# Packed rows in the second gather pass of a four-layer graph network, with the packing moved into the set-up

## The chip, the core and the metric

One core of a Trainium2 chip runs the whole program. The metric is the device time of one execution in microseconds (us); the time before is the median of three runs, 4724.46 us (4723.17 to 4725.53). The profile is one execution recorded by the hardware profiler. Its engines are called PE (TensorE), DVE (VectorE), ACT (ScalarE), POOL (GpSimd) and SP (SyncE, which here issues DMAs and relays semaphores).

## The reference

There are 6250 nodes with 256 features and 106250 edges sorted by their destination, the last of which for each node is a loop to itself. Four layers follow one another, each with a normalisation ahead and a residual behind it:

```python
edge_index = stack([src, dst])
h = relu(layernorm(x)); x = x + L0(h, weight, bias, edge_index, edge_weight)   # hyperbolic layer
h = relu(layernorm(x)); x = x + L1(h, edge_index, W, b, mag_w, mag_b, attn_w)  # softmax over incoming edges
h = relu(layernorm(x)); x = x + L2(h, edge_index, W, a)                        # exp(-leaky_relu) weights, elu
h = relu(layernorm(x)); x = x + L3(h, src, dst, w_neigh, w_self, b_self)       # plain mean
# L1 in its core:
scores = h[src] @ a_s + h[tgt] @ a_t
mx = maximum(segment_max(scores, tgt), -1e9)
ex = exp(scores - mx[tgt]); se = segment_sum(ex, tgt)
agg = segment_sum(h[src] * (ex / (se[tgt] + 1e-10))[:, None], tgt)
```

Each layer thus gathers a row of a table for each edge and adds it up, with a weight, by destination. The loops to itself are an entry of their own in the edge list; from the second layer on the kernel handles them apart.

## The kernel before

**Blocks, steps, rows.** The nodes form 49 blocks of 128. The edge list is cut into rows of 128 edges (`words`, then `src_tab` and `dst_tab`, one column a row). A step is one row for one block: a row that two blocks share makes two steps, so 782 rows (`LT`) make 830 steps (`S_REAL`). In a step one indirect DMA of POOL fetches 128 table rows of 259 numbers into a slot of a ring in `X`, ACT scales a one-hot of the destinations by the edges' weights, PE multiplies the one-hot with the slot into PSUM, and DVE adds the product to the block's sum in `A` (`add_sum`). In the table's rows, 256 numbers are features, and `AUX`, `AUX2`, `AUX3` hold scalars such as a score.

**Four passes.** The first (`gathers_layer0`, line 587) takes 832 steps with a ring of 48 slots. The second (`gathers(0)`, line 597, `softmax_sums`, index q = 0) gathers once for each of the 830 steps into a ring of 40 slots; the slot of a step is known ahead (`ring[:, k, :]`). The third and fourth (`gathers_of_rows`, line 609, q = 1 and 2) gather only the 782 packed rows: a row that two steps share is fetched once, and PE, ACT and SP read from tables which slot a step uses (`slot_row`), which batch of five rows must have landed (`need_row`), and after which step a batch is free (`end_row`). SP relays landings and frees (`rows_relayed`), since these counts sit in its registers.

**Where the packing is made.** While the second pass runs, DVE builds these tables in 21 of its 42 groups of 20 steps: `row_tables(0..8)` and `pack_rows(9..20)`, called at step 5 of a group. They work on 128 x 830 numbers in the last part of `X` and end in `row_src`, the list of source nodes of the packed rows, which lies over `w_tab`.

**A group in the second pass.** DVE waits for the next group's 20 rows and copies their scores in one instruction (`best_scores`, line 1841, at step 6 of the group before), PE turns them, DVE scans for running maxima (`row_maxima`, `row_links`, `group_maxima`, steps 8, 10, 12), and at step 14 `softmax_exponents` writes the peaks into column `AUX3` of the 20 slots and hands the differences to ACT, whose exponentials scale the next group's one-hots. At a group's start DVE loads 20 block numbers into registers (`blocks_at`) ahead of line 1886.

**Set-up.** DVE makes the edge words while it takes the statistics of x (`first_stats`, `fields`, `move`, lines 1253 to 1295); PE turns words into columns; ACT normalises x, and SP stores the table of the first pass in seven parts. POOL starts to gather when the last part is stored. DVE then makes the number of each step's block (`block_row`) on one partition, moves the weights (line 1365) and starts the first pass.

**Between passes** SP brings x back from DRAM into `X` in seven parts as ring slots come free (`x_back`, `part_back`). All order is written out by hand with semaphores; each engine runs its own list of instructions.

Of the kernel before, what the change touches and what calls it, by code (L numbers as in the profile page):

```python
# [54 lines left out]
X_LATE = (3, 4, 5)  # L55
# [17 lines left out]
RINGS = SLOTS // BATCH  # L73
LB = -(-LT // BATCH)
LAST_ROWS = LT - (LB - 1) * BATCH
BLOCK_BITS = (NB - 1).bit_length()
BLOCK_TOP = 25
assert BLOCK_BITS == 6 and P < LB <= 2 * P and SLOTS % BATCH == 0
# [12 lines left out]
def gnn_program(nc, x, src, dst, edge_weight, w0, bias0, w1, b1, mag_w, mag_b, attn_w, w2, a2,  # L91
                w_neigh, w_self, b_self, out):
    with ExitStack() as ctx:
# [21 lines left out]
        block_tab = misc[64:65, 0:S].bitcast(I32)  # L115
# [16 lines left out]
        slot_row = misc[0:1, 0:S].bitcast(I32)  # L132
        needs = S_REAL // BATCH
        need_row = misc[32:33, D + P:D + P + 2 * needs].bitcast(I32)
        end_row = misc[96:97, 0:4 * P].bitcast(I32)
        assert D + P + 2 * needs <= S
# [8 lines left out]
        ecols = sb("ecols", [P, 18, RING])  # L145
# [9 lines left out]
        blocks_dram = nc.dram_tensor("blocks_dram", [1, S], I32, kind="Internal").ap()  # L155
        ends_dram = nc.dram_tensor("ends_dram", [P, 4], I32, kind="Internal").ap()
# [25 lines left out]
        ring = x_flat[:, 0:SLOTS * W].rearrange("p (k w) -> p k w", k=SLOTS)  # L182
        run_max = x_flat[0:GR, SLOTS * W:SLOTS * W + P]
        back_max = x_flat[0:GR, SLOTS * W + P:SLOTS * W + 2 * P]
        assert SLOTS * W + 2 * P <= NB * D
# [16 lines left out]
        pack_blk_i = row_src[:, 0:S_REAL]  # L202
        pack_a, pack_b = (x_flat[:, NB * D - n * S_REAL:NB * D - (n - 1) * S_REAL] for n in (2, 1))
        pack_a_i, pack_b_i = pack_a.bitcast(I32), pack_b.bitcast(I32)
        assert 2 * S_REAL <= UN * D and SLOTS * W + 2 * P <= (NB - UN) * D
        row_limit, row_ends, row_ends_i = coef[:, 0, 0:2], coef[:, 0, 2:4], coef[:, 0, 4:8].bitcast(I32)
# [35 lines left out]
        assert 10 * GR + 11 + NG <= 18 * RING  # L242
# [38 lines left out]
        last_dst = g_flat[:, o:o + EC]  # L281
        assert o + EC <= RING * W
        wraw = onehot[:, :, :].rearrange("p k e -> p (k e)").rearrange("p (n c d) -> p n c d", n=4, c=2)
        iota_i = plain_flat[:, 8 * P:10 * P].bitcast(I32)
        part_i = plain_flat[:, 10 * P:10 * P + 2].bitcast(I32)
        words_tab, field_tab = same_tab[:, :].bitcast(I32), w_tab[:, :].bitcast(I32)
        words_tab_f = same_tab[:, :]
        block_row = misc[0:1, 0:S].bitcast(I32)
# [12 lines left out]
        def slots_at(engine, first, n):  # L301

            return nc.values_load_multi_w_load_instructions(
                slot_row[0:1, first:first + n], engines=(engine,), min_val=0, max_val=SLOTS - 1,
                skip_runtime_bounds_check_because="a row's number less a multiple of SLOTS")[1]

        def needs_at(engine, q, first, n):

            at = (q - 1) * needs + first
            return nc.values_load_multi_w_load_instructions(  # L310
                need_row[0:1, at:at + n], engines=(engine,), min_val=(q - 1) * LB + 1, max_val=q * LB)[1]

        def ends_at_batch(q, first, n):

            if first < P < first + n:
                return [*ends_at_batch(q, first, P - first), *ends_at_batch(q, P, first + n - P)]
            at = first % P * 4 + (q - 1) * 2 + first // P
            return nc.values_load_multi_w_load_instructions(
                end_row[0:1, at:at + 4 * n - 3:4], engines=(mybir.EngineType.SP,), min_val=SLOTS + base(q) + 1,
                max_val=SLOTS + base(q) + S_REAL)[1]  # L320
# [4 lines left out]

        def batch_turns(j):

            return sum(i * SLOTS + j * BATCH < S_REAL for i in range(TURNS))
# [42 lines left out]
        def landed(eng, s):  # L371

            f = s // LAND
            eng.wait_ge(sem(f"batch0_{f % (SLOTS0 // LAND)}"), 16 * LAND * (f // (SLOTS0 // LAND) + 1))

        def batch_in(eng, q, i, j, ahead=0):

            eng.wait_ge(sem(f"batch_in{j}"), 16 * BATCH * (q * batch_turns(j) + i + ahead + 1))
# [5 lines left out]
        def row_batch_in(eng, q, n):  # L384

            j = n % RINGS
            before = BATCH * batch_turns(j) + (q - 1) * sum(rows_in_batch(m) for m in range(j, LB, RINGS))
            eng.wait_ge(sem(f"batch_in{j}"), 16 * (before + BATCH * (n // RINGS) + rows_in_batch(n)))

# [17 lines left out]
        def _(sp):  # L407
# [17 lines left out]
            sp.dma_start(bias_s, b_self.rearrange("(p d) -> p d", p=1)).then_inc(sem("weights_in"), 16)  # L425
# [11 lines left out]
            for c in range(OUTER):  # L437
# [5 lines left out]
                store_part(c)  # L443
            sp.wait_ge(sem("rows_kept"), 1)
# [4 lines left out]
            def steps_out():  # L449
# [5 lines left out]
                sp.dma_start(blocks_dram, block_tab).then_inc(sem("steps_out"), 16)  # L455
# [10 lines left out]
            def x_back(q):  # L466
                sp.wait_ge(sem("x_kept"), 16 * OUTER * (q + 1))
                for c in (OUTER - 1, *range(OUTER - 1)):
                    if c + 1 < OUTER:
                        slots = min(SLOTS, -(-(c + 1) * UN * D // W))  # L470
                        sp.wait_ge(sem("used"), base(q + 1) + min(slots if c + 2 < OUTER else SLOTS, S_REAL - S + SLOTS))
                    part_back(c)

            def last_row(c):

                low, high = c * UN * D // W, min(SLOTS - 1, -(-(c + 1) * UN * D // W) - 1)
                return max(r for r in range(LT - SLOTS, LT) if low <= r % SLOTS <= high)

            def rows_relayed(q):

                behind, frees = (BATCH, LB) if q == 1 else (1, LB - RINGS)
                for n in range(LB + behind):
                    if n < LB:
                        row_batch_in(sp, q, n)
                        sp.sem_inc(sem("rows_landed"), 1)  # L485
# [8 lines left out]
                    if q == 1:  # L494
                        for c in range(OUTER - 1):
# [13 lines left out]
            sp.wait_ge(sem("used"), SLOTS + S0)  # L509
            sp.wait_ge(sem("x_padded"), 2)  # L510
# [15 lines left out]
            sp.wait_ge(sem("steps_out"), 16 * (EC + 2))  # L526
            sp.wait_ge(sem("row_tables"), 1)
            sp.dma_start(pack_blk_i, blocks_dram[:, 0:S_REAL].to_broadcast([P, S_REAL])).then_inc(sem("steps_out"), 16)
            sp.wait_ge(sem("row_tables"), 2)
            sp.dma_start(ends_dram, row_ends_i).then_inc(sem("steps_out"), 16)  # L530
            sp.wait_ge(sem("steps_out"), 16 * (EC + 4))
            sp.dma_start(end_row, ends_dram.rearrange("(o p) j -> o (p j)", o=1)).then_inc(sem("steps_out"), 16)
            sp.wait_ge(sem("row_tables"), 4)
            x_back(0)
# [8 lines left out]
            sp.wait_ge(sem("steps_out"), 16 * (EC + 5))  # L543
            sp.wait_ge(sem("x_kept"), 16 * OUTER * 2)
            part_back(OUTER - 1)
# [22 lines left out]
        def _(pool):  # L568
# [12 lines left out]
            pool.tensor_copy(iota_node[:, :], iota_i).then_inc(sem("numbers_made"), 1)  # L581

            def gathers_layer0():
                for s in range(S0):
                    if s % LAND == 0 and s >= SLOTS0:
# [3 lines left out]
                                            ).then_inc(sem(f"batch0_{s // LAND % (SLOTS0 // LAND)}"), 16)  # L589

            def gathers(q):
                pool.wait_ge(sem("x_kept"), 16 * OUTER * (q + 1))
                for s in range(S_REAL):
                    if s % BATCH == 0:

# [1698 lines left out]
```

## Time and profile before

| | us |
|---|---|
| median of three runs | 4724.46 |
| span of the profiled execution, first to last instruction | 4721.5 |
| median less span, what lies around it | 2.96 |
| PE busy | 3108.5 (66%) |
| DVE busy | 3193.8 (68%) |
| ACT busy | 1879.8 (40%) |
| POOL busy | 3072.0 (65%) |

The page gives no time of its own for the profiled execution beside this span. Busy shares are means over all passes. POOL's gathers count as busy while their descriptors are written; the 0.3 us between two gathers are not. The page's chain of work that ended last is followed back only to about 2490 us, the end of the second pass, and consists there of POOL's gathers (29% of the span) and "issue" (10%); for what lies before one has to look at waits.

### The profile page before, as it was taken

The page shows a single profiled execution, that of the slowest core. Times are in us where ns is not written, and L with a number is a line of the kernel's source. Part 1 is how long each engine was busy: PE and PEld are TensorE (multiplying, and loading weights), DVE is VectorE, ACT ScalarE, POOL GpSimd, SP SyncE. Part 2 cuts the span into 40 slices and gives each one's busy share as a digit, 9 for nine tenths or more (in the row PEclk, how much of TensorE's full clock was granted, in tenths as well). Part 3 has the DMA queues.
Part 4 walks back from the last instruction along what each step waited for, and adds up shares of the span by engine and source line. Part 5 has one row for each costly group of instructions (what it writes and reads, how often), then busy time and mean ns, then how long its engine had stood idle before and what let it go on. Part 6 is the DMA issues. An engine that isn't in the chain of part 4 may idle for free. (4 is left out here: it accounts for less than half of the span.)

```text
span 4721.5 us, 61078 instructions
## 1 busy us (share of the span) xinstructions
PE 3108.5 (66%) x11120; PEld 2118.3 (45%) x11120; DVE 3193.8 (68%) x10170; ACT 1879.8 (40%) x5041; POOL 3072.0 (65%) x3241
## 2 busy tenths in 40 slices
PE   2888888887554566666665476666665666666665
PEld 1566566665432333333334244444443544444443
DVE  8999999998874666666668455555557545454545
ACT  5555555556772333333335544444447300000000
POOL 2777777774007777777760677777772377777775
PEclk6999999998776777777777788888887888787877
DMA  5545445542134433433334555454554544444434
GB/s 176 139 134 133 132 132 134 133 131 71 55 108 112 106 105 105 114 107 107 107 104 138 133 138 135 134 135 133 133 137 120 163 114 115 113 109 115 114 107 138
DMA packets 286380, 574.92 MB, mean 122 GB/s; under 512 B 61827, under 2 KB 169343, under 8 KB 286018
## 3 DMA queue, kind: packets, MB, share of 16 engines
q0 software_dynamic: 154848, 428.00, 34.2%
q1 hardware_dynamic: 98832, 107.71, 7.3%
q10 hardware_dynamic: 32338, 35.30, 2.6%
q8 instruction: 116, 1.90, 0.2%
q14 instruction: 246, 2.02, 0.1%
HBM read 518.68 MB, written 52.10 MB: 121 GB/s over the span
## 5 line engine op out<-in xcount | busy, mean ns | idle before, releaser
L609 POOL DMA_INDIRECT X<-table,w_tab x1564 | 1481.9, 948 | 751.7 <-issue 473.7
L730 PE MATMUL psum<-X,onehot 128*128 x3320 | 1101.3, 479 | 631.0 <-ACT onehot L887 240.7
L730 PEld LDWEIGHTS psum<-X,onehot 128*128 128x128 f32 x3320 | 714.6, 233 | 937.5 <-issue 811.7
L1429 DVE SCALAR_TENSOR_TENSOR A<-A,psum 128x259 f32 x1660 | 702.3, 423 | 631.3 <-PE psum L730 512.5
L597 POOL DMA_INDIRECT X<-table,src_tab x830 | 790.0, 952 | 490.9 <-DMA table<-H 238.4
L587 POOL DMA_INDIRECT X<-table,src_tab x832 | 793.6, 954 | 328.7 <-issue 235.2
L887 ACT ACTIVATE onehot<-G,zero_col,ecols 128x128 f32<-128x128 bf16 x1660 | 687.4, 481 | 649.3 <-PE psum L739 423.6
L1429 DVE SCALAR_TENSOR_TENSOR A<-A,same_tab,psum 128x259 f32 x1620 | 775.1, 478 | 115.6 <-PE psum L739 14.9
L748 PE MATMUL psum<-H,G 128*128 x1664 | 565.8, 427 | 192.5 <-DVE G L1519 182.0
L739 PE MATMUL psum<-X,onehot 128*128 128x259 f32 x1660 | 613.8, 507 | 114.5 <-DVE A L1429 90.1
L717 PE MATMUL psum<-X,onehot 128*128 128x259 f32 x1664 | 542.1, 412 | 14.6 <-ACT onehot L887 14.6
L739 PEld LDWEIGHTS psum<-X,onehot 128*128 128x128 f32 x1660 | 365.4, 245 | 259.1 <-ACT onehot L887 164.7
L748 PEld LDWEIGHTS psum<-H,G 128*128 128x128 f32 x1664 | 305.5, 205 | 357.9 <-issue 322.4
L887 ACT ACTIVATE onehot<-onehot,zero_col,coef 128x128 f32<-128x128 bf16 x832 | 347.3, 481 | 107.1 <-DVE coef L1562 95.7
L1220 ACT COPY onehot<-psum 128x256 f32<-128x256 f32 x49 | 18.2, 372 | 911.8 <-PE psum L703 911.8
L717 PEld LDWEIGHTS psum<-X,onehot 128*128 128x128 f32 x1664 | 340.2, 206 | 82.7 <-ACT onehot L887 29.0
L1519 DVE SCALAR_TENSOR_TENSOR G<-psum,X 128x257 f32<-128x257 f32 x832 | 346.0, 417 | 32.3 <-DMA X<-table,src_tab 28.9
L1414 DVE TENSOR_TENSOR G<-psum,dst_tab 128x1280 bf16<-128x1280 f32 x168 | 249.4, 1486 | 38.7 <-ACT onehot L887 38.6
L887 ACT ACTIVATE ecols<-ecols,zero_col 128x20 f32<-128x20 f32 (+2 forms) x178 | 49.9, 302 | 500.0 <-DVE ecols L1879 285.4
L1526 DVE TENSOR_SCALAR onehot<-iota_b,dst_tab 128x128 bf16<-128x128 bf16 x832 | 217.3, 261 | 0.0
L777 PE MATMUL psum<-ident,ecols 128*20 128x128 f32 x42 | 16.1, 383 | 283.3 <-DVE ecols L1841 283.3
L966 ACT COPY ecols<-X 128x1 f32 x830 | 95.3, 191 | 263.6 <-SPq L485 261.2
(424 smaller groups left out, 3226.5 us busy)
## 6 DMA issues: line engine op xcount, KB each, us to landing
plain<-rows_dram ACTq DMA_DIRECT2D x168, 160.0 KB, 3.2
plain<-rows_dram SPq DMA_DIRECT2D x104, 256.0 KB
X<-table,src_tab POOLq DMA_INDIRECT x1662, 2.8
X<-table,w_tab POOLq DMA_INDIRECT x1564, 2.8
table<-H SPq DMA_DIRECT2D x21, 906.5 KB, 5.9
x_dram<-X SPq DMA_DIRECT2D x21, 896.0 KB, 4.1
X<-x_dram SPq DMA_DIRECT2D x14, 896.0 KB, 5.4
table<-A SPq DMA_DIRECT2D x7, 906.5 KB, 7.2
```

The costliest lines, as they stand in the source:

```text
L587: pool.indirect_dma_start(ring0[:, s % SLOTS0, :], None, table, bass.IndirectOffsetOnAxis(src_tab[:, s:s + 1], 0)).then_inc(sem(f"batch0_{ ...
L597: pool.indirect_dma_start(ring[:, s % SLOTS, :], None, table, bass.IndirectOffsetOnAxis(src_tab[:, s:s + 1], 0)).then_inc(sem(f"batch_in{s ...
L609: pool.indirect_dma_start(ring[:, r % SLOTS, :], None, table, bass.IndirectOffsetOnAxis(row_src[:, r:r + 1], 0)).then_inc(sem(f"batch_in{r ...
L717: pe.matmul(psum[:, s % ACC_BANKS, 0:W], hots0[:, s % HOTS0, :], ring0[:, s % SLOTS0, :], start=True, stop=True).then_inc(sem("used"), 1)
L730: pe.matmul(psum[:, k % ACC_BANKS, 0:W], hots[:, k % HOTS, :], blk(ring, slot[k % GR], 0, W), start=True, stop=True).then_inc(sem("used"), 1)
L739: pe.matmul(psum[:, k % ACC_BANKS, 0:W], hots[:, k % HOTS, :], ring[:, k, :], start=True, stop=True).then_inc(sem("used"), 1)
L748: pe.matmul(psum[:, 4 + s % 4, 0:D + 1], oht[:, s // B0 % 2, s % B0, :], blk(H, at, 0, D + 1), start=True, stop=True).then_inc(sem("own_ro ...
L887: return act.activation(out_, in_, f, **kw)
L1414: return tt(out_, numbers.rearrange("p (o n) -> p o n", o=1).to_broadcast([P, n, P]), dst_tab[:, bass.ds(first, n)].rearrange("p (s o) -> ...
L1429: stt(total, total, same, psum[:, t % ACC_BANKS, 0:W], ALU.mult, ALU.add).then_inc(sem("sum_added"), 1)
L1519: stt(junk0[:, q, k % 2, at:at + D + 1], psum[:, 4 + s % 4, 0:D + 1], 1.0, ring0[:, s % SLOTS0, 0:D + 1], ALU.mult, ALU.mult, accum_out=en ...
L1526: ts(equal0[:, s % GR0, :], iota_b[:, :], dst_tab[:, s:s + 1], None, ALU.is_equal).then_inc(sem("equal_0"), 1)
```

## The change

The second pass gathers the 782 packed rows too, and one function serves all three packed passes. The ring has 45 slots. The packing moves to the set-up: POOL makes one-hots of where each list row's columns go, PE multiplies the edge words with them (each sum has one non-zero term), the result goes by way of DRAM into `row_src`, and the step tables are made from the block numbers of each row's first and last edge. In the second pass DVE copies the scores one slot at a time, the chain of maxima moves from steps 6 to 14 to steps 10 to 17, and the peaks no longer overwrite column `AUX3`: ACT adds each step's peak to its slot, since two steps can share one. All 21 packing calls leave the second pass. The diff, cut to its core:

```diff
-X_LATE = (3, 4, 5)
+X_LATE = (3, 4, 5, 6)
-RINGS = SLOTS // BATCH
+RING_SLOTS = 45
+RINGS = RING_SLOTS // BATCH
+REACH = P + NB - 1
+SCORES_AT = 11
...
-                behind, frees = (BATCH, LB) if q == 1 else (1, LB - RINGS)
+                behind, frees = ((7, LB), (BATCH, LB), (1, LB - RINGS))[q]
...
+            sp.wait_ge(sem("rows_tabled"), 2)
+            sp.dma_start(bias_s, b_self.rearrange("(p d) -> p d", p=1)).then_inc(sem("weights_in"), 16)
+            sp.wait_ge(sem("packed_kept"), 1)
+            sp.dma_start(packed_dram, packed_rows).then_inc(sem("packed_moved"), 16)
...
-            x_back(0)
+            sp.wait_ge(sem("x_kept"), 16 * OUTER)
+            rows_relayed(0)
+            sp.wait_ge(sem("maxima_t"), NG)
+            part_back(OUTER - 1)
...
+            pool.wait_ge(sem("to_rows"), 2)
+            pool.wait_ge(sem("normed_first"), 2 * UN)
+            for c in range(EC):
+                pool.tensor_scalar(to_row_a[:, c, :], reach_row, to_a[:, c:c + 1], None, ALU.is_equal)
+                ins = pool.tensor_scalar(to_row_b[:, c, :], reach_row, to_b[:, c:c + 1], None, ALU.is_equal)
+            ins.then_inc(sem("row_hots"), 1)
...
+            pool.wait_ge(sem("rows_packed"), 1)
             pool.wait_ge(sem("src_kept"), 1)
             pool.wait_ge(sem("table_stored"), 16 * OUTER)
             gathers_layer0()
-            pool.wait_ge(sem("used"), SLOTS + S0)
-            pool.iota(row_src[:, 0:S], [[1, S]], base=0, channel_multiplier=0).then_inc(sem("numbers_made"), 1)
-            pool.wait_ge(sem("table_stored"), 16 * OUTER * 2)
-            gathers(0)
-            for q in (1, 2):
+            pool.wait_ge(sem("packed_moved"), 32)
+            for q in (0, 1, 2):
                 pool.wait_ge(sem("table_stored"), 16 * OUTER * (q + 2))
                 gathers_of_rows(q)
...
+            pe.wait_ge(sem("row_hots"), 1)
+            pe.wait_ge(sem("words_moved"), 2)
+            for w in range(EC):
+                a, z = 0, min(P, LT - w * P)
+                out_ = psum[:, 4 + w // 4, w % 4 * P:w % 4 * P + P]
+                more, far = w + 1 < EC, NB - 1
+                pe.matmul(out_[:, 0:z], placed[:, w, P:2 * P], to_row_a[:, w, far:far + z], start=True, stop=False)
+                ins = pe.matmul(out_[:, 0:min(z, P - 1)], placed[:, w, 0:P], to_row_b[:, w, far + 1:far + 1 + min(z, P - 1)],
+                                start=False, stop=not more)
...
+            def add_peak(s, slot):
+                if s:
+                    act.wait_ge(sem("peak_in"), s)
+                cell = blk(ring, slot[s % GR], AUX3, AUX3 + 1)
+                act.activation(cell, peaks_g[s // GR % 2][:, s % GR:s % GR + 1], ACT.Identity, bias=cell).then_inc(sem("peak_in"), 1)
...
+                            if q == 0 and k == 0:
+                                act.wait_ge(sem("used"), SLOTS + base(0) + s)
+                                add_peak(s, slots_now)
+                            if q == 0 and k + 1 < GR and s + 1 < S_REAL:
+                                add_peak(s + 1, slots_now)
                             weigh(q, i, h * GR + k)
...
+            def edges_placed():
+                dve.wait_ge(sem("weights_turned"), 1)
+                chain(ts(placed.bitcast(I32), words, (1 << SRC_BITS) - 1, None, ALU.bitwise_and))
+                chain(stt(placed, words_f, ARRIVED, placed.bitcast(I32), ALU.is_lt, ALU.mult))
+                dve.sem_inc(sem("words_moved"), 1)
...
             first_stats(6)
+            edges_placed()
             first_rstd(6)
...
-            def best_scores(i, h):
-                ring_in(0, i, h)
-                dve.tensor_copy(cand, ring[:, h % 2 * GR:h % 2 * GR + GR, AUX2]).then_inc(sem("scores"), 1)
+            def copy_own_scores(i, h):
+                first = i * SLOTS + h * GR
+                n = min(GR, S_REAL - first)
+                need = needs_at(mybir.EngineType.DVE, (first + n) // BATCH - 1, 1)[0]
+                slot = slots_at(mybir.EngineType.DVE, first, n)
+                dve.wait_ge(sem("rows_landed0"), need)
+                for k in range(n):
+                    ins = dve.tensor_copy(own_scores[h % 2][:, k:k + 1], blk(ring, slot[k], AUX2, AUX2 + 1))
+                ins.then_inc(sem("scores"), 1)
...
-                dve.tensor_copy(ring[:, h % 2 * GR:h % 2 * GR + GR, AUX3], psum[:, 7, 0:GR])
+                stt(peaks_g[h % 2], dst_tab[:, g * GR:g * GR + GR], float(P), psum[:, 7, 0:GR], ALU.is_lt, ALU.mult)
...
-                            if k == 5:
-                                row_tables(i * 2 + h)
-                                pack_rows(i * 2 + h)
-                            if k == 6:
-                                best_scores(i, h + 1)
-                            if k == 14:
+                            if k == SCORES_AT - 1:
+                                copy_own_scores(i, h + 1)
+                            if k == SCORES_AT + 6:
                                 softmax_exponents(i, h + 1)
```

In the set-up DVE also computes each list row's first and last block in `fields` (five small instructions), fills one-hots and three columns of numbers for the step tables (`step_tables`, `packed_kept`) and, between two of the weight moves, writes the turned tables (`steps_kept`); the five instructions that made `block_row` go.

## Rows read from the trace of the kernel before

**Rows 1.** POOL's instructions by line and shape: busy us, mean ns, idle before, releasers.

```profile
L609 POOL DMA_INDIRECT X<-table,w_tab x1564 | 1481.9, 948 | 751.7 <-issue 473.7 <-DMA table<-H 144.8 <-DMA table<-A 130.3
L597 POOL DMA_INDIRECT X<-table,src_tab x830 | 790.0, 952 | 490.9 <-DMA table<-H 238.4 <-issue 224.8 <-PE psum L739 27.7
```

**Rows 2.** POOL's waits, whole span: us in total, times, longest us.

```profile
POOL X L609 <- SPq L493: 3.0, 7, 0.8
```

**Rows 3.** Busy time by stage, second and third pass: each engine's us and count.

```profile
1420.00:2463.00 1043.00, 624.58 (x1934) 383.92 (x1934) 667.81 (x1741) 359.04 (x890) 789.95 (x830) 0.74 0.40 108
2607.00:3587.00 980.00, 635.04 (x2423) 406.76 (x2424) 533.24 (x1235) 460.71 (x1729) 741.06 (x782) 0.84 0.50 135
```

**Rows 4.** DVE's waits from 1460 to 2430 us, second pass.

```profile
DVE ecols L1841 <- DMA X<-table,src_tab: 202.8, 39, 10.7
DVE ecols L1886 <- issue: 36.3, 38, 1.3
```

**Rows 5.** Timeline of DVE, second pass: start us, us, what, idle before.

```profile
2276.92 0.18 DVE L1841 COPY ecols<-X 128x20 f32<-128x20 f32 x1 [5.89 <-DMA X<-table,src_tab]
...
2284.40 0.18 DVE L1879 TENSOR_TENSOR ecols<-X,psum 128x20 f32<-128x20 f32 x1
...
2289.69 0.16 DVE L1886 SCALAR_TENSOR_TENSOR ecols<-psum,ecols 128x1 f32<-128x1 f32 x1 [0.94 <-issue]
...
2301.89 0.18 DVE L1841 COPY ecols<-X 128x20 f32<-128x20 f32 x1 [5.86 <-DMA X<-table,src_tab]
...
2451.86 0.18 DVE L1841 COPY ecols<-X 128x20 f32<-128x20 f32 x1 [5.76 <-DMA X<-table,src_tab]
...
2486.15 5.50 DVE L1429 SCALAR_TENSOR_TENSOR A<-A,same_tab,psum 128x259 f32 x9
```

**Rows 6.** Timeline of POOL: single gathers of the first and second pass.

```profile
81.97 1.13 POOL L587 DMA_INDIRECT X<-table,src_tab  x1 [75.51 <-DMA table<-H]
...
144.83 0.95 POOL L587 DMA_INDIRECT X<-table,src_tab  x1 [0.30 <-issue]
...
1419.96 0.95 POOL L597 DMA_INDIRECT X<-table,src_tab  x1 [238.44 <-DMA table<-H]
...
1744.61 1.72 POOL L597 DMA_INDIRECT X<-table,src_tab  x1 [0.30 <-issue]
...
1951.54 0.95 POOL L597 DMA_INDIRECT X<-table,src_tab  x1 [0.30 <-issue]
...
2461.50 0.95 POOL L597 DMA_INDIRECT X<-table,src_tab  x1 [0.30 <-issue]
```

**Rows 7.** Timeline of ACT, second pass, and its one-column copies in the third.

```profile
1934.63 0.49 ACT L887 ACTIVATE ecols<-ecols,zero_col 128x20 f32<-128x20 f32 x2 [5.62 <-DVE ecols L1879]
1935.03 5.88 ACT L887 ACTIVATE onehot<-G,zero_col,ecols 128x128 f32<-128x128 bf16 x14
...
2637.74 1.93 ACT L966 COPY ecols<-X 128x1 f32 x20
```

**Rows 8.** Timeline of DVE, second pass: beside two gathers of POOL.

```profile
1744.48 1.02 DVE L2062 SCALAR_TENSOR_TENSOR X<-X 128x830 int32<-128x830 int32 x1
...
1951.94 0.18 DVE L1841 COPY ecols<-X 128x20 f32<-128x20 f32 x1 [3.63 <-DMA X<-table,src_tab]
```

**Rows 9.** Timeline of DVE and PE, set-up and start of the first pass.

```profile
14.42 1.09 DVE L1279 SCALAR_TENSOR_TENSOR A<-G,A 128x896 int32<-128x896 int32 x1
...
54.24 3.25 PE L640 MATMUL psum<-ident,A 128*128 128x128 f32 x14 [30.82 <-DVEq L1314]
...
62.08 0.17 DVE L1261 SCALAR_TENSOR_TENSOR cols<-cols 128x7 f32<-128x7 f32 x1
62.28 0.17 DVE L1262 SCALAR_TENSOR_TENSOR mv<-cols 128x7 f32<-128x7 f32 x1
...
66.04 0.20 DVE L1267 RECIPROCAL cols<-cols 128x7 f32<-128x7 f32 x1 [3.60 <-ACT cols L887]
...
78.83 0.59 DVE L1352 COPY misc<-misc 1x840 int32<-1x840 int32 x1
...
137.07 0.60 PE L717 MATMUL psum<-X,onehot 128*128 128x259 f32 x2
```

More of the change, by code:

```diff
@@ L386, in row_batch_in @@
             j = n % RINGS
-            before = BATCH * batch_turns(j) + (q - 1) * sum(rows_in_batch(m) for m in range(j, LB, RINGS))
+            before = LAND * len(range(j, S0 // LAND, SLOTS0 // LAND)) + q * sum(rows_in_batch(m) for m in range(j, LB, RINGS))
             eng.wait_ge(sem(f"batch_in{j}"), 16 * (before + BATCH * (n // RINGS) + rows_in_batch(n)))
@@ L464, in part_back @@
                              ).then_inc(sem(f"x_back{c in X_LATE:d}"), 16)
[L466 to L472, printed above, removed]
             def last_row(c):
-                low, high = c * UN * D // W, min(SLOTS - 1, -(-(c + 1) * UN * D // W) - 1)
-                return max(r for r in range(LT - SLOTS, LT) if low <= r % SLOTS <= high)
+                low, high = c * UN * D // W, min(RING_SLOTS - 1, -(-(c + 1) * UN * D // W) - 1)
+                return max(r for r in range(LT - RING_SLOTS, LT) if low <= r % RING_SLOTS <= high)
             def rows_relayed(q):
-                behind, frees = (BATCH, LB) if q == 1 else (1, LB - RINGS)
+                behind, frees = ((7, LB), (BATCH, LB), (1, LB - RINGS))[q]
                 for n in range(LB + behind):
@@ L493, in rows_relayed @@
                         sp.sem_inc(sem("rows_free"), 1)
-                    if q == 1:
-                        for c in range(OUTER - 1):
+                    if q < 2:
+                        for c in range(OUTER if q else OUTER - 1):
                             if last_row(c) // BATCH == m:
@@ L588, in gathers_layer0 @@
                                             bass.IndirectOffsetOnAxis(src_tab[:, s:s + 1], 0)
[L589 to L594, printed above, removed]
-                        pool.wait_ge(sem("used"), base(q) + s + BATCH)
-                    pool.indirect_dma_start(ring[:, s % SLOTS, :], None, table,
-                                            bass.IndirectOffsetOnAxis(src_tab[:, s:s + 1], 0)
-                                            ).then_inc(sem(f"batch_in{s // BATCH % (SLOTS // BATCH)}"), 16)
+                                            ).then_inc(sem(f"batch_in{s // LAND % (SLOTS0 // LAND)}"), 16)
             def gathers_of_rows(q):
@@ L652, in _ @@
             ins.then_inc(sem("dst_turned"), 1)
+            pe.wait_ge(sem("to_turn"), 1)
+            for c in range(EC):
+                n = min(P, S_REAL - c * P)
+                ins = pe.matmul(psum[0:1, 6, 0:LB], ones_b[0:n, :], ends_hot[0:n, c, :], start=(c == 0), stop=(c == EC - 1))
+            ins.then_inc(sem("steps_turned"), 1)
+            pe.wait_ge(sem("to_turn"), 2)
+            for c in range(EC):
+                ins = pe.transpose(psum[0:97, 2 + c // 4, c % 4 * P:c % 4 * P + P], to_turn[:, c, :], ident[:, :])
+            ins.then_inc(sem("steps_turned"), 1)
             pe.wait_ge(sem("same_kept"), 1)
@@ new lines, in steps_kept @@
+            def steps_kept():
+                dve.wait_ge(sem("steps_turned"), 2)
+                for a, z in ((0, 512), (512, S)):
+                    ins = dve.tensor_copy(misc[0:97, a:z].bitcast(I32), psum[0:97, 2 + a // 512, 0:z - a])
+                chain(ins)
+                for q in range(3):
+                    ts(end_row[:, q * LB:q * LB + LB], psum[0:1, 6, 0:LB], float(SLOTS + base(q)), None, ALU.add)
+                n = 512 // BATCH
+                dve.tensor_copy(need_row[:, 0:n], psum[32:33, 2, BATCH - 1:BATCH * n:BATCH])
+                a = BATCH * n + BATCH - 1 - 512
+                dve.tensor_copy(need_row[:, n:needs], psum[32:33, 3, a:a + BATCH * (needs - n - 1) + 1:BATCH])
+                chain(dve.memset(ones_row, 1.0))
+                dve.sem_inc(sem("rows_tabled"), 2)
@@ L2188, in _ @@
             tt(H[:, :, AUX2], H[:, :, AUX2], col("t1"), ALU.mult)
[L2189 to L2190 removed]
+            chain(tt(col("x2"), H[:, :, AUX3], col("t1"), ALU.mult))
+            ts(col("x2"), col("x2"), -1.0, -1e9, ALU.mult, ALU.add)
+            chain(dve.memset(H[:, :, AUX3], 0.0))
             for c in range(OUTER):
```

294 lines of the change are left out of this document (128 added, 166 removed).

## The prediction

> **What bounds the kernel now.** I first read POOL's instructions by line [rows 1]: it issues the indirect gathers, one for each 128 rows, and no line of any engine is busy longer. The second pass (line 597) has 830 gathers, the third and fourth (line 609) 782 each. Before nearly every gather stands an idle time with the releaser "issue": 0.3 us that belong to the gather itself. Without the one wait for the table at its start, the second pass costs (790.0 + 224.8 + 27.7) / 830 = 1.256 us a gather, the two packed ones (1481.9 + 751.7 - 144.8 - 130.3) / 1564 = 1.2523. A ring that runs full would show as a wait of POOL; in the packed passes it comes to 3.0 us in all [rows 2], in the second pass to nothing above the 0.3. So all three are paced by POOL. By stages [rows 3] the second pass takes 1043 us, the third 980, and no engine but POOL is near three quarters busy.
>
> The second question is how much room the consumers have. In the second pass VectorE waits once in each group of 20 steps for rows to land before it copies the scores: 202.8 us in 39 groups, 5.2 each [rows 4]. A group late in the pass goes from 2276.92 to 2301.89, 24.97 us, of which 5.86 are that wait; its work is 19.1 us [rows 5].
>
> **The sum.** Durations are from the profiled execution, with a span of 4721.5 us; the median of the runs is 4724.46, 2.96 above. I keep these 2.96 for what lies around the span.
>
> (a) Gathers. The second pass now gathers 782 packed rows. At the 1.2523 of [rows 1] POOL needs 979.3 us instead of 1042.5 (first gather 1419.96, last one ends 2462.45 [rows 6]): -63.2. Of these 60.1 are 48 gathers, and 3.1 the gathers that the packing stretched (below).
>
> (b) VectorE in a group of the second pass. The budget is 20 x 782/830 gathers of 1.25 us, 23.6 us. One copy of 20 scores (0.18) goes; 20 copies of one column come, with 21 more numbers loaded into registers. The present load of 20 block numbers costs 36.3 / 38 = 0.96 us [rows 4], so 1.0. A dynamic one-column copy is not shown on VectorE; ScalarE does 20 of them in 1.93 us [rows 7], 0.1 each. The upper end is 0.20, the spacing of two dependent small instructions [rows 9]; the lower is 0.06. I take 0.1, by the row that is the same work. Then 19.1 - 0.2 + 1.0 + 2.1 = 22.0 (21.1 to 23.9). The exponents now come at step 17 instead of 14: from the end of line 1879 to line 1886 VectorE had 5.1 us of other work [rows 5], less three sums 3.4. ScalarE must in that time do two exponentials (0.49 [rows 7]), load 20 slots (about 1 as above), wait for the last product of the group, add two peaks and scale one one-hot (0.2, 0.2, 0.4), and TensorE one product (0.60 [rows 9]): 3.0 to 3.9 with the handovers, against 3.4 + 0.9 for line 1886 to the next sum. I add 0.3 (0 to 0.6): w = 22.3, 1.3 below the budget, so POOL still paces. The packing instructions leave 21 groups; that gives VectorE time, not the kernel.
>
> (c) ScalarE: 830 one-column additions. At the spacing of [rows 7] (0.2 for a small instruction, 5.88 / 14 = 0.4 for a scaling) a group costs 20 x 0.6 + 2 = 14 us of 23.6, beside VectorE. Cover gone at 1.08 a step; behind each addition stands the scaling that TensorE waits for.
>
> (d) The tail of the second pass. Before, the last gather ends at 2462.45, the copy for the last whole group starts at 2451.86, 1.9 us after its last row's gather, and the last sum ends at 2491.65 [rows 5, 6]: 29.2 after the last gather. Now that group ends at row 771, in a batch whose last gather is seven before the end: 7 x 1.25 = 8.8, plus 1.9 and 0.3 for SP's relay, so its copies start 6.6 before the last gather's end. One group later (22.3 less ten loads, 0.5) the ten last copies begin, 1.0; from there 20.6 us less four sums of 0.63, 18.1, remain. Sum 34.4: +5 (+3 to +8). Parts of x read back late hide behind the merge and the combine that follow.
>
> (e) The set-up. Five small VectorE instructions in the fields, one goes: +0.5 (0.3 to 1.0, at 0.1 to 0.2 each [rows 9]). Placing the words, 1792 columns in two instructions: 1.09 for 896 [rows 9], so 2.2 and 1.2 to 2.2; it falls into the 3.60 us that VectorE waits for ScalarE at 66.04 [rows 9]: 0 to +1, I take 0.3. The 26 packing products at 3.25 / 14 [rows 9] take 6 us, done near 74; POOL's 14 comparisons lie between 34 and 50. POOL's first gather is released by the last table part at 81.97 [rows 6]: it comes 0.8 later, and the products hide. After that VectorE has some 24 more small instructions (0.2 each, a few 0.6) and five fewer (about 3.9 in all), and reaches the first sums 4 us later (1 to 7). The first pass's ring has 48 slots; the 49th gather at 144.83 [rows 6] needs four products, the fourth at 137.7 [rows 9]. The room, 7 us, holds. Cover gone, each us beyond is a us lost. +0.8 (0.5 to 4).
>
> (f) Ring of 45: SP frees a batch once used and once the batch seven on has landed; the landing, 1.9, fits into the 6.25 us of the next batch. At most the 3.0 us of [rows 2] are won in the later passes. 0.
>
> Sum: 4721.5 - 63.2 + 5 + 0.8 = 4664.1, and with the 2.96: 4667 us.
>
> **A rule against the change.** Stretched gathers can be seen: the one at 1744.61 takes 1.72 instead of 0.95 [rows 6], while a packing instruction of 1.02 us runs on VectorE [rows 8]. The score copy of 0.18 at 1951.94 [rows 8] lies in a gather that takes 0.95 [rows 6]: short copies stretch nothing. The Trainium skill, "SBUF — State Buffer", section "SBUF: two separate sides", says that an fp32 copy within SBUF on VectorE shuts GpSimd out of a shared port for the whole instruction, so that it cannot write descriptors. By that rule the 830 added copies would be a cost on POOL; the trace agrees for the long instructions and does not for the short one.
>
> **Rivals.**
> P. The copies hold the gathers. 830 copies follow one another 20 at a time; if POOL stands still for all of their 2.1 us, 41.5 groups x 2.1 = 87 us: 4754, slower than before. It needs gathers of about 3 us once in each group; it decides from 57/41.5 = 1.4 us a group. For it the stretched gather of [rows 6], against it the unstretched one. The Trainium skill's page "SBUF — State Buffer" would make this of the copies.
> A. VectorE paces. With copies at 0.20 and the boundary at 0.6, w = 23.9 + 0.6 = 24.5, 0.9 over the budget: 41 x 0.9 = 37 us more, and 2 more of tail: 4706. For it: only 1.3 us of room. Against: ScalarE's rate for the same copy.
> B. ScalarE paces. If nothing of an addition and a scaling overlaps (0.3 + 0.5 us long [rows 7]) and each is followed by a handover, which I estimate at 0.2, a step costs 1.2: 20 x 1.2 + 2 = 26, and the boundary behind it 1 more: 41 x 3.4 = 140 us, 4807, slower. It decides from 1.08 a step, and beats the time before from 57 / 41 = 1.4 us a group. For it: one engine now carries two instructions a step in a chain. Against it: addition k+1 is issued before scaling k, so its semaphore has 0.4 us to arrive.
> D. Nothing comes of it: POOL isn't what the second pass waits for, 4724. Against it stand [rows 2, 4].
>
> **Chances.** Forecast 0.70 (own range 4655 to 4682), A 0.15, P 0.06, B 0.05, D 0.04. From no change a measurement of this kernel can tell about 0.2%, 9.4 us. Faster: forecast and most of A, 0.87; same: D and a little of A, 0.05; slower: P, B, 0.08. Range: the low end by copies that cost less and a tail of +3, 4655; the high end takes in A, 4708.
>
> **What would show it.** Right: POOL's 782 gathers of the second pass at 1.25 to 1.26 us with no releaser but issue, VectorE waiting 1 to 2 us in each group for landed rows, first gather near 82.8, pass from first gather to last sum about 1014 us. Wrong: waits of POOL for SP's frees and none of VectorE for rows (A); gathers of several us beside the copies (P); TensorE waiting for the one-hots at every step (B); a first gather behind the packing products (e).

## The result and the profile after

The changed kernel takes 4772.41 us (median of 4 runs, 4771.47 to 4775.18) against 4723.82 beside it: a ratio of 1.0100, 95% interval 1.0085 to 1.0114. The forecast was 4667, 4655 to 4708, and faster; it is 49 us slower. One pass holds nearly all of it. First come POOL's gathers of the changed kernel, with what ended the idle time before each:

```profile
82.60 1.73 POOL L593 DMA_INDIRECT X<-table,src_tab  x1 [36.34 <-DMA table<-H]
...
1420.75 0.94 POOL L604 DMA_INDIRECT X<-table,w_tab  x1 [290.42 <-DMA table<-H]
...
2474.61 0.94 POOL L604 DMA_INDIRECT X<-table,w_tab  x1 [2.56 <-SPq L489]
...
2488.36 0.95 POOL L604 DMA_INDIRECT X<-table,w_tab  x1 [0.30 <-issue]
...
2654.15 0.94 POOL L604 DMA_INDIRECT X<-table,w_tab  x1 [164.84 <-DMA table<-H]
```

The second pass starts 0.8 us later than in [rows 6]; its last gather ends at 2489.31 instead of 2462.45, 26.9 later with 48 gathers fewer; the next pass starts at 2654.15 instead of 2607.21, 46.9 later. What follows takes 2115.5 us to the end of the span, against 2114.3 before. The stage against [rows 3] (columns: us, then busy us and count of PE, PEld, DVE, ACT, POOL, then the granted clock, DMA share, GB/s):

```profile
1421.00:2490.00 1069.00, 644.98 (x1904) 403.08 (x1904) 745.41 (x2431) 484.55 (x1676) 739.49 (x782) 0.75 0.37 98
```

POOL is busy 50 us less in a stage 26 us longer, so it waits. POOL's waits over the whole span, against [rows 1, 2] (us in total, times, longest):

```profile
POOL X L604 <- issue: 694.9, 2281, 0.3
...
POOL X L604 <- SPq L489: 109.8, 62, 3.6
```

Waits for SP's frees were 3.0 us before, all in the later passes [rows 2]; now 58 of the 62, 108.6 us, lie in the second pass. SP frees a batch when the sums have used it, so the consumers are late. VectorE's waits from 1460 to 2430 us, 37 groups, against [rows 4]:

```profile
DVE ecols L1912 <- issue: 60.9, 42, 2.3
DVE A L1498 <- PE psum L743: 57.4, 159, 2.7
DVE ecols L1961 <- issue: 43.0, 37, 1.2
DVE G L1483 <- ACT onehot L893: 29.3, 37, 1.3
DVE ecols L1912 <- SPq L481: 17.4, 8, 3.5
```

The wait for rows was 202.8 us and is 17.4. New are 60.9 us of "issue" ahead of the copies; the waits for TensorE and ScalarE come to 86.7 us, where they were 12.8. One group on VectorE (start us, us, what, idle before):

```profile
2007.43 0.17 DVE L1955 TENSOR_TENSOR ecols<-ecols,psum 128x20 f32<-128x20 f32 x1
...
2011.18 0.16 DVE L1961 SCALAR_TENSOR_TENSOR ecols<-psum,ecols 128x1 f32<-128x1 f32 x1 [1.17 <-issue]
...
2012.05 0.48 DVE L1498 SCALAR_TENSOR_TENSOR A<-A,ecols,psum 128x259 f32 x1
2012.71 0.48 DVE L1498 SCALAR_TENSOR_TENSOR A<-A,same_tab,psum 128x259 f32 x1 [0.17 <-DVE A L1498]
2013.57 0.48 DVE L1498 SCALAR_TENSOR_TENSOR A<-A,same_tab,psum 128x259 f32 x1 [0.37 <-PE psum L743]
2014.43 0.48 DVE L1498 SCALAR_TENSOR_TENSOR A<-A,same_tab,psum 128x259 f32 x1 [0.38 <-PE psum L743]
2015.71 1.49 DVE L1483 TENSOR_TENSOR G<-psum,dst_tab 128x1280 bf16<-128x1280 f32 x1 [0.80 <-ACT onehot L893]
2017.12 4.24 DVE L1498 SCALAR_TENSOR_TENSOR A<-A,same_tab,psum 128x259 f32 x7
2023.28 1.26 DVE L1912 COPY ecols<-X 128x1 f32 x9 [1.92 <-SPq L481]
2024.88 1.52 DVE L1912 COPY ecols<-X 128x1 f32 x11 [0.34 <-issue]
```

From the last sum at 2021.36 to the end of the copies at 2026.40 VectorE spends 5.04 us on 20 numbers. At the group's start (from 2011.18) sums come 0.86 apart and wait for products, and the comparison (line 1483) waits for one-hots. The cost of the copies is plain in the rows of the instruction queues (instruction, count, shortest, median and longest ns, first and last start):

```profile
L316 DVEq TENSOR_LOAD <-misc x37: 1570/1578/1587, 1470.3 to 2414.2; - x37
L316 PEldq TENSOR_LOAD <-misc x37: 1356/1360/1371, 1483.5 to 2427.0; - x37
...
L1912 DVEq FUSED_REGOPS  x740: 69/69/75, 1472.4 to 2418.4; - x185
L1912 DVE COPY ecols<-X x740: 152/154/156, 1472.5 to 2418.6; 128x1 f32 x185
```

Loading 20 slots takes 1.58 us (the first of the four lines), and each copy has an address computed ahead of it (FUSED_REGOPS), 0.069 us, on the same queue. The same view gives the length of a group, since TensorE loads once in each: (2427.0 - 1483.5) / 36 = 26.21 us. POOL's 18.84 gathers of 1.25 take 23.55. The forecast had 22.3 for VectorE.

### The profile page after: what moved, and what is told of

Its sections match the earlier page's. It is cut to its first block and busy times, and to the rows that moved or that the text cites. A ratio compares the mean times of both kernels' runs of the same rounds, so it can differ in the third digit from the quotient of the medians.

```text
span 4769.6 us, 66127 instructions
## 1 busy us (share of the span) xinstructions
PE 3169.1 (66%) x11179; PEld 2163.7 (45%) x11179; DVE 3297.1 (69%) x10942; ACT 2014.4 (42%) x5871; POOL 3034.4 (64%) x3211
## 5 line engine op out<-in xcount | busy, mean ns | idle before, releaser
L604 POOL DMA_INDIRECT X<-table,w_tab x2346 | 2221.5, 947 | 1392.1 <-issue 694.9
L743 PE MATMUL psum<-X,onehot 128*128 x4980 | 1746.8, 499 | 752.0 <-ACT onehot L893 321.5
L743 PEld LDWEIGHTS psum<-X,onehot 128*128 128x128 f32 x4980 | 1112.1, 243 | 1207.6 <-issue 1006.1
L593 POOL DMA_INDIRECT X<-table,src_tab x832 | 794.6, 955 | 289.5 <-issue 238.2
L893 ACT ACTIVATE onehot<-G,zero_col,ecols 128x128 f32<-128x128 bf16 x1660 | 728.7, 479 | 219.8 <-PE psum L743 166.4
L730 PE MATMUL psum<-X,onehot 128*128 128x259 f32 x1664 | 539.1, 409 | 16.3 <-ACT onehot L893 16.3
L730 PEld LDWEIGHTS psum<-X,onehot 128*128 128x128 f32 x1664 | 337.1, 204 | 83.3 <-ACT onehot L893 30.5
L1583 DVE SCALAR_TENSOR_TENSOR G<-psum,X 128x257 f32<-128x257 f32 x832 | 347.8, 419 | 26.6 <-DMA X<-table,src_tab 23.6
L893 ACT ACTIVATE ecols<-ecols,zero_col 128x20 f32<-128x20 f32 (+2 forms) x178 | 49.9, 302 | 724.9 <-DVE ecols L1955 515.0
L980 ACT ACTIVATE X<-ecols,X 128x1 f32 x830 | 233.1, 281 | 61.3 <-issue 42.2
L893 ACT ACT_TABLE_LOAD x131 | 168.1, 1283 | 81.0 <-DVE ecols L1955 57.4
L1912 DVE COPY ecols<-X 128x1 f32 x830 | 115.2, 154 | 106.8 <-issue 66.4
```

What stands on the lines that cost most here:

```text
L593: pool.indirect_dma_start(ring0[:, s % SLOTS0, :], None, table, bass.IndirectOffsetOnAxis(src_tab[:, s:s + 1], 0)).then_inc(sem(f"batch_in ...
L604: pool.indirect_dma_start(ring[:, r % RING_SLOTS, :], None, table, bass.IndirectOffsetOnAxis(row_src[:, r:r + 1], 0)).then_inc(sem(f"batch ...
L730: pe.matmul(psum[:, s % ACC_BANKS, 0:W], hots0[:, s % HOTS0, :], ring0[:, s % SLOTS0, :], start=True, stop=True).then_inc(sem("used"), 1)
L743: pe.matmul(psum[:, k % ACC_BANKS, 0:W], hots[:, k % HOTS, :], blk(ring, slot[k % GR], 0, W), start=True, stop=True).then_inc(sem("used"), 1)
L893: return act.activation(out_, in_, f, **kw)
L980: act.activation(cell, peaks_g[s // GR % 2][:, s % GR:s % GR + 1], ACT.Identity, bias=cell).then_inc(sem("peak_in"), 1)
```

## The experiments

Theory T: a loop through VectorE sets the second pass: copies, maxima, exponents, then ScalarE's peaks and one-hots, TensorE's products, and the sums up to the next copies. The rivals were that only VectorE's amount of work counts (W), that ScalarE paces (B), and that SP's relays hold POOL (S). The length of a group is read in every kernel as above; in the kernel before, where TensorE loads nothing in this pass, from VectorE's load of the block numbers. The ratio of a run is to executions of the kernel before that ran beside it.

| kernel | median us | ratio to before, 95% interval | a group, us |
|---|---|---|---|
| before | 4723.82 | | 25.15 |
| changed | 4772.41 | 1.0100 (1.0085 to 1.0114) | 26.21 |
| e1_at8 | 4729.34 | 1.0012 (1.0003 to 1.0022) | 25.19 |
| e6_no_peaks | 4719.40 | 0.9994 (0.9985 to 1.0004) | 24.94 |
| e5_twice | 4820.95 | 1.0208 (1.0191 to 1.0225) | 27.36 |
| e9_load_twice | 4773.18 | 1.0107 (1.0091 to 1.0122) | 26.22 |
| e12_load_again | 4824.34 | 1.0216 (1.0199 to 1.0233) | 27.54 |
| e8_ends5 | 4769.43 | 1.0097 (1.0082 to 1.0113) | 26.19 |
| e2_act | 4682.25 | 0.9913 (0.9896 to 0.9929) | 24.01 |
| e7_act_ends5 | 4683.15 | 0.9918 (0.9904 to 0.9931) | 24.06 |
| e13_mid_ends20 | 4684.80 | 0.9911 (0.9895 to 0.9928) | 24.11 |
| e11_act_mid | 4664.02 | 0.9877 (0.9860 to 0.9893) | 23.55 |
| e10_act_ends5_at9 | 4705.96 | 0.9966 (0.9954 to 0.9978) | 24.46 |

**The place of the chain.**

```diff
-SCORES_AT = 11
+SCORES_AT = 8
```

> One constant differs from the changed kernel: the copies of the scores and the chain of maxima start three sums earlier (step 7 of a group, exponents at step 14, as before the change). Nothing is left out. Theory T: VectorE sets the second pass, at 25.75 us a group, of which some 23.5 are its own work (the copies with the load of their slots take 5.0) and 2.2 are waits for TensorE and ScalarE at the start of a group, because the exponents come too late. Then these waits fall to about 0.5, the group to 24.0 to 24.2 us, and the time by 41 x 1.6 = 65 us to about 4705 (4690 to 4720). Rival W: only the amount of VectorE's work counts and not its place: 4772 +- 5. Rival S: POOL is held by SP, which frees a batch only after it has relayed a later landing; the place of the copies does not touch that: 4772 +- 5.

Measured 4729: 43 us back, against W and S, but less than T's 65 and outside its range of 4690 to 4720. ScalarE's waits from 1460 to 2400 us in e1_at8 fit that:

```profile
ACT onehot L893 <- PE psum L743: 209.1, 37, 7.4
...
ACT X L980 <- PE psum L743: 59.0, 37, 2.4
```

The second line was 10.5 us in the changed kernel. The exponents are early now, but the first peak of a group waits for the last product of the group before, 1.6 us in each group: two steps may share a slot. VectorE's waits for products at the starts of groups fell from 30.4 us to 1.0, and those behind the copies rose from 23.3 to 39.8. So waits moved; whether this is all of what T lacks was not tried apart.

**ScalarE's peaks.** The two calls of `add_peak` and the wait for `peak_in` go.

> Changed kernel without ScalarE's additions of the peaks; it leaves out the peaks in the rows, the load of the slots stays. Theory T: the first one-hot of a group comes 0.65 us earlier and the following ones 0.4 instead of 0.57 us apart, so VectorE's waits at the group's start (2.2 us) shrink by about 1.2: 41 x 1.2 = 50 less, 4722 (4705 to 4745). Rival B (ScalarE sets the pace): 20 x 0.16 + 0.65 = 3.9 us a group go, POOL becomes the bound: about 4672. Rival W (only VectorE's own work counts): 4772 +- 5.

Measured 4719, T's 4722, and neither the 4672 of B nor the 4772 of W. ScalarE's one-hots of the changed kernel come 0.57 us apart, each with its addition, and then it waits for the next exponents (ScalarE's timeline, and its waits from 1460 to 2400 us):

```profile
2010.08 0.48 ACT L893 ACTIVATE onehot<-G,zero_col,ecols 128x128 f32<-128x128 bf16 x1
2010.46 0.28 ACT L980 ACTIVATE X<-ecols,X 128x1 f32 x1
2010.65 0.48 ACT L893 ACTIVATE onehot<-G,zero_col,ecols 128x128 f32<-128x128 bf16 x1
```

```profile
ACT ecols L893 <- DVE ecols L1955: 442.2, 35, 14.1
```

It is idle for 12.6 us of a group and does not pace; its additions lengthen the loop at its start.

**The copies and the load, once more each.**

```diff
                 for k in range(n):
+                    dve.tensor_copy(e_flat[:, SPARE_AT + k:SPARE_AT + k + 1], blk(ring, slot[k], AUX2, AUX2 + 1))
+                for k in range(n):
                     ins = dve.tensor_copy(own_scores[h % 2][:, k:k + 1], blk(ring, slot[k], AUX2, AUX2 + 1))
```

> Changed kernel in which VectorE makes the 20 copies of a group twice (the first time into unused columns), from the same registers, so that the slots are loaded once. Nothing is left out. Theory T with copies at 0.14 us apart, as the trace of the changed kernel has them: 41.5 x 20 x 0.14 = +116, and some more in the tail: about 4892 (4880 to 4905). Were a copy 0.1 us, as forecast, +83: 4855. If VectorE did not set the pace, its 2.8 us would partly vanish in its waits (2.7 us a group): below 4830.

Measured 4821, +48.5: by its letter the third case, which speaks against T. But the trace shows that less than the 2.8 us was put in. VectorE in one group of e5_twice:

```profile
2024.14 2.77 DVE L1913 COPY ecols<-X 128x1 f32 x20 [1.93 <-issue]
2026.83 1.29 DVE L1915 COPY ecols<-X 128x1 f32 x20
```

The second 20 copies have no address computed ahead of them and take 1.29 us, not 2.8. The group grew by 1.15, so nine tenths of what was put in came out. This also splits a copy: about 0.065 us of its own and 0.07 for the address.

> Changed kernel in which VectorE loads the 20 slots of a group twice into registers; copies as in the changed kernel. Nothing is left out. Theory T: the load of 1.58 us is paid in full because VectorE can do nothing else meanwhile and sets the pass: 41.5 x 1.58 = 66 in the pass, 4838 (4825 to 4848). If the loads lie beside waits that VectorE has anyway: 4772 to 4790.

Measured 4773: the second load appears nowhere in the trace (36 loads by VectorE, 26.22 us apart, one in each group), so this run says nothing on T. In e12_load_again it stays:

```diff
-                slot = slots_at(mybir.EngineType.DVE, first, n)
+                early = slots_at(mybir.EngineType.DVE, first, n)
+                slot = slots_at(mybir.EngineType.DVE, first, n)
+                slot = [*early[:n // 2], *slot[n // 2:]]
```

> The changed kernel in which VectorE loads the 20 slots of a group twice and uses the first load for ten copies and the second for ten, so that both loads stay in the program (in e9_load_twice the second one did not appear in the trace). Nothing is left out. Theory T: one more load of 1.58 us a group on the engine that sets the pass; 0.9 of it as for the doubled copies, 41.5 x 1.42 = 59: 4831 (4822 to 4840). If it falls into waits that VectorE has anyway: 4772 to 4785.

Measured 4824, +52, inside T's range; the first line of e12_load_again's queues shows two loads a group, now of two lengths:

```profile
L316 DVEq TENSOR_LOAD <-misc x68: 1348/1468/1595, 1471.0 to 2381.4; - x68
```

The shorter is 1.35 us, and the group grew by 1.33. What VectorE does between its eleventh sum and the copies is paid in full.

**The copies on ScalarE.** It takes the 20 scores after its last one-hot, from the slots it loads for the peaks anyway.

```diff
@@ VectorE, softmax_sums
-                            if k == SCORES_AT - 1:
-                                copy_own_scores(i, h + 1)
@@ ScalarE, weighted
-                            slots_now = slots_at(mybir.EngineType.Activation, first, min(GR, S_REAL - first))
+                            slots_now = slots_next[0]
...
+                            else:
+                                slots_next[0] = copy_own_scores(i, h + 1)
                             group_coefs(q, i, h + 1)
```

> Changed kernel with the 20 score copies of a group made by ScalarE, after its last one-hot of the group before, from the slots that it loads for the peaks anyway; VectorE loads no slots. Nothing is left out, the maxima stay at steps 11 to 17. Theory T: VectorE loses 5.0 of 25.75 us a group and no longer sets the pace; POOL does, at 1.25 us a gather; the waits of POOL for frees (106 us in the pass) go, the tail after the last gather falls from 20 above that of before to about 5 above: 4772 - 87 - 15 = about 4670 (4660 to 4690). Rival B: ScalarE sets the pace (14 us of one-hots and peaks, a load of slots, and the chain at the group's start); 20 more copies on it make it no faster: 4772 or more. Rival S (SP's relays hold POOL): 4772.

Measured 4682: inside T's range, faster than both kernels, and 15 above the forecast of the change. POOL's waits in e2_act from 1430 to 2560 us:

```profile
POOL X L604 <- issue: 234.0, 768, 0.3
POOL X L604 <- SPq L489: 18.3, 8, 2.8
```

Eight waits, one every 127 us: every 20 batches, where SP loads 20 numbers for its frees. Two kernels cut this load alone into parts, in e2_act and in the changed one (`m % GR` becomes `m % BATCH`, so five numbers at a time).

> The kernel of e2_act (ScalarE copies the scores), and SP loads the steps after which batches are free 5 batches at a time instead of 20. Nothing is left out. In e2_act POOL still waited 18.3 us in the second pass, in 8 waits of 1.5 to 2.9 us that come every 127 us, that is every 20 batches, where SP loads 20 numbers into registers and checks each. Theory L (that load holds SP's next free, and the ring of 45 leaves no room for it): the waits go, second pass 994.0 - 15 to 18, the time 4682 - 16 = 4666 (4661 to 4671). Rival: the same loads in four parts cost the same in sum, or something else comes every 100 rows: 4682 +- 3.

> Changed kernel, with SP's load of 5 instead of 20 numbers alone; VectorE copies the scores as in the changed kernel. Nothing is left out. Theory T (VectorE with its waits sets the second pass, POOL's waits are its shadow): 4772, at most 4 us less where a late landing held the copies. Rival S (the loads of SP add to the pass whoever sets it): 4772 - 18 = 4754.

In the changed kernel nothing (4769), as T had it. In e2_act nothing either (4683), where 16 us were expected: POOL's last gather ends 8 us earlier, but the last sum at the same time, 2453. So a second limit lies at about the same height. ScalarE in e7_act_ends5:

```profile
2004.02 1.19 ACT L983 COPY ecols<-X 128x1 f32 x10 [1.15 <-issue]
2005.41 1.18 ACT L983 COPY ecols<-X 128x1 f32 x10 [0.20 <-issue]
2014.26 0.50 ACT L893 ACTIVATE ecols<-ecols,zero_col 128x20 f32<-128x20 f32 x2 [7.67 <-DVE ecols L1958]
...
2026.53 0.86 ACT L893 ACTIVATE onehot<-G,zero_col,ecols 128x128 f32<-128x128 bf16 x2
2028.57 0.53 ACT L983 COPY ecols<-X 128x1 f32 x4 [1.17 <-issue]
```

The copies follow the last one-hot and the load, and then ScalarE stands idle for 7.67 us while VectorE makes the maxima. Copies before the last four one-hots should shorten that loop:

```diff
+                            if q == 0 and k == 15 and not (last and h):
+                                slots_next[0] = copy_own_scores(i, h + 1)
```

> As e7_act_ends5, but ScalarE copies the next group's scores after its one-hot for step 15, not after the last one. Nothing is left out. In e7_act_ends5 POOL waits only 8 us in the second pass, and a group takes 23.89 us where POOL's 18.84 gathers take 23.55. Theory C: what still costs is a chain on ScalarE itself: exponents, 20 peaks and one-hots (11.4 us), load of the slots (1.4), copies (2.4), and then VectorE's maxima (7 to 8 us, in which ScalarE idles) until the next exponents, 23 to 24 us in sum. With the copies before the last four one-hots this chain is 2.3 us shorter and POOL sets the pass: a group 23.55, the pass 14 us shorter, 4668 (4662 to 4674). Rival: the rows are not in at step 15, ScalarE waits for them with four one-hots behind it: 4680 to 4700.

> As e11_act_mid, but SP again loads the steps after which batches are free 20 at a time, as the changed kernel does. Nothing is left out. With POOL setting the second pass, what holds POOL is paid: in e2_act it waited 18.3 us in 8 waits, every 20 batches, less 8 x 0.3 that stand before every gather: +16, 4680 (4674 to 4684). Were the load of 20 hidden, as forecast for the ring of 45 (0, at most 3 us): 4664 to 4667.

e11_act_mid: 4664.02, with a group at POOL's 23.55. e13_mid_ends20, with SP's load of 20 back: 4684.80, just above the expected 4674 to 4684. In the traces the pass takes 18 us more from first gather to last sum, 1029.2 against 1011.4; it also starts 3.7 us later, which belongs to what lies ahead of it. POOL's waits from 1430 to 2560 us, first e11_act_mid, then e13_mid_ends20:

```profile
POOL X L604 <- issue: 239.1, 785, 0.3
POOL X L604 <- DMA table<-H: 147.8, 1, 147.8
```

```profile
POOL X L604 <- issue: 234.9, 771, 0.3
POOL X L604 <- SPq L489: 18.6, 8, 2.8
```

In e11_act_mid no wait for frees is left. By the same measure e7_act_ends5 takes 1028.4 us and e2_act 1030.6. So with ScalarE's loop shortened, SP's load costs 18 us; with SP's load in parts, the loop costs 17; with either one in place, taking away the other gives 2 at most.

> As e7_act_ends5, with the chain of maxima at steps 9 to 15 instead of 11 to 17. Nothing is left out. If POOL sets the pass in e7_act_ends5, the place of the chain is worth nothing there but some us in the tail, where the last two groups follow the last gather: 4660 to 4668. If the chain at the start of a group still costs POOL, 5 us or more below e7_act_ends5; if VectorE waiting earlier for the scores holds back sums, slower than e7_act_ends5.

Measured 4706, 23 slower than e7_act_ends5: the third case. VectorE waits for the scores earlier in its list, and the sums behind stand with it; a group takes 24.46. That reading fits the longer wait (161.7 us in 37 groups, against 122.6 in 38, from 1500 to 2400 us), but was not tried apart.

## Why the prediction was wrong, by its steps

(b) is the step that failed: w = 22.3, where the loop takes 26.2. The load and the copies cost more than the sum has for them, and the wait at the boundary of two groups was put far too low. The load of the slots was set at 1.0 from an idle time of 0.96 [rows 4]. That idle time is the part of the load that stuck out behind sums still running; the load itself was in the same trace, in the rows of the queues, and was not read. VectorE's load of the 20 block numbers before:

```profile
L297 DVEq TENSOR_LOAD <-misc x38: 1347/1352/1368, 1483.1 to 2413.6; - x38
```

After, with the number for the landing and the first address, (60.9 + 17.4) / 37 = 2.1 us stand ahead of and within the copies, some of it late rows: +1.1. The copies were set at 2.1 by ScalarE's rate [rows 7], and take 2.8: +0.7. The address of a slot takes VectorE's queue 69 ns and ScalarE's 55, in the changed kernel too, a ratio of 0.80. The Trainium skill, "Advanced Engine Details and Errata", section "Clock Domains", gives VectorE's sequencer on this chip 0.96 GHz and the other engines' 1.2, the same ratio; these rows agree. ScalarE's 1.93 us for 20 copies [rows 7] divided by the measured ratio would be 2.4 (an estimate), so this is a part of the 0.7 and not all of it. The wait for the block numbers ahead of line 1961 took 0.2 more: their load is 1.57 us here, where it was 1.35.

The boundary was set at 0.3. The waits for TensorE and ScalarE are (57.4 + 29.3) / 37 = 2.3 a group, against 12.8 us in 38 groups before: +1.7 over the 0.3. Most of it lies at the starts of groups: there VectorE waits 30.4 us for products and 29.3 for one-hots, before 1.3 and none; behind the copies it waits 23.3 us for products, before 11.5. The sum in (b) priced how long ScalarE and TensorE would be late for the *first* sum, and that one hardly waits (4.3 us in all groups). What it left out shows in two places. Before the change ScalarE ran ahead until it had to wait for products (one-hots from 1460 to 2430 us):

```profile
L887 ACT ACTIVATE onehot<-G,zero_col,ecols 128x128 f32<-128x128 bf16 x762 | 323.8, 482 | 415.6 <-PE psum L739 409.0
```

In the changed kernel no such wait is left: a group starts with no one-hot and no product in stock, and the following sums and the comparison at step 3 wait. And the products are slow. TensorE in the group shown above, then its busy time and granted clock (the number behind the count):

```profile
2010.69 5.55 PE L743 MATMUL psum<-X,onehot 128*128 x16 [2.07 <-ACT onehot L893]
```

```profile
2007.00:2010.00 3.00, 1.31 (x6) 1.00 0.46 124
2012.00:2014.00 2.00, 2.00 (x6) 0.50 0.39 110
```

TensorE stands idle for 2.07 us until the first one-hot comes, and soon after its granted clock is 0.50 (1.2 GHz) instead of 1.00 (2.4 GHz). Products then come 0.86 us apart, while one-hots come every 0.57; (b) had 0.60 for a product [rows 9]. Of the 159 waits for products, 150, with 54.2 of the 57.4 us, end a stretch of 0.86 us at that lower level. In e1_at8 and e6_no_peaks, where the one-hots come earlier, the waits for products at the starts are 1.0 us and none. No run holds the clock, so how much of the boundary belongs to it and how much to the missing stock stays open.

Together 22.3 + 1.1 + 0.7 + 0.2 + 1.7 = 26.0, of the 26.2 measured. Without any boundary, 22.0 + 1.1 + 0.7 + 0.2 = 24.0 is already above the budget of 23.6: by this estimate VectorE's own costs take the pace from POOL, and the waits make the loss large.

From first gather to last sum the prediction had 1014 us, and it is 2539.2 - 1420.8 = 1118.4, 104 more; 4667 + 104 = 4771.

Rival A, VectorE paces, was the right one in kind, and its signs came: POOL waits for SP's frees, and VectorE hardly for rows. It stood at a chance of 0.15 and with a price of 24.5 us a group, not 26.2; even its 4706 was far off, and the range went with it. P fell: none of the 782 gathers of the second pass takes over 1.05 us, and the one beside the copies at 2024.88 takes what every other takes.

```profile
2024.66 0.95 POOL L604 DMA_INDIRECT X<-table,w_tab  x1 [0.30 <-issue]
```

The rule of the Trainium skill, "SBUF — State Buffer", section "SBUF: two separate sides", that the prediction applies to the copies is not seen for these. B fell with e6_no_peaks and ScalarE's idle time, D with e11_act_mid.

(a) failed in the changed kernel, where POOL waits; its rate is right once POOL paces: in e11_act_mid the 782 gathers go from 1422.38 to 2400.87, 1.2513 us each, and the whole gain of the forecast is there. (c) held in its rate, 0.57 us a step for 0.6, though not in what it hides behind. (d) comes near where POOL paces: 2433.79 - 2400.87 = 32.9 us from the last gather to the last sum in e11_act_mid, for 34.4; but there ScalarE makes the copies, so its terms are not tested, and in the changed kernel it is 49.9. (e) held: the first gather at 82.60 for 82.8, the second pass 0.8 later. (f) failed too, hidden behind (b): the ring of 45 with SP's loads of 20 was priced at 0 from landing times alone, and costs 18 us once POOL sets the pace. Without the failure of (b) the change would by that have come out near 4667 + 18 = 4685, an estimate that e13_mid_ends20, whose frees are those of the change, bears out.

## What to carry to other kernels

When the work of one engine fills nearly all of another's period, count the loop and not the engine: what it waits for, who has stock in hand when it starts, where its dynamic addresses and register loads stand in its queue, and at which clock TensorE makes its products. Take the length of a register load from the queue's own row; the idle time before the next instruction shows only what sticks out. When taking away a wait gives nothing, look for a second limit at the same height before dropping the first: here each of two cost 17 to 18 us only with the other gone.

## What was not expected of the hardware

A load of 20 registers takes 1.2 to 1.6 us on every engine seen: 1.35 and 1.58 on VectorE, 1.26 and 1.43 on ScalarE, 1.36 on TensorE, 1.20 on SyncE. A copy of one column at a dynamic address costs VectorE 0.14 us, half of it for the address. The length of VectorE's load is not set by the count alone: it is 1.35 us for the 20 block numbers before and 1.57 after, and in e12_load_again, where both loads take the same 20 slots, it goes from 1.35 to 1.60; why stays open. TensorE's granted clock falls to 0.50 within a group of the second pass, and with it the distance of two products grows to 0.86 us.
